# Graph network of four layers: opening spreads moved off TensorE, attention scores in fp32, last layer norm reordered

**Profiler page.** How to read it: one execution, slowest core, us unless ns; L and a number is a source line. 1 busy time by engine, 2 the same in 40 slices (tenths; PEclk the granted TensorE clock), 3 DMA queues, 4 the chain that set the end, 5 groups by cost and what they waited for, 6 DMA issues and landing times.

```text
span 297.8 us, 4758 instructions; the slowest of 8 cores (295.9 to 297.8 us)
## 1 busy us (share of the span) xinstructions
PE 286.3 (96%) x1676; PEld 251.6 (84%) x1676; DVE 200.6 (67%) x591; ACT 124.7 (42%) x265; POOL 84.8 (28%) x93
## 2 busy tenths in 40 slices
PE   4999999999999999999999999999999999999990
PEld 3589888888888888888888888898989898899990
DVE  5884686768677654766761244758778888787764
ACT  4451423233324636544432256353225344366552
POOL 3160021121120349844810036513104040311102
PEclk9999999999999999999999999999999999999997
DMA  7997579400400500513541000000000000001112
GB/s 172 309 330 215 101 202 242 128 0 16 128 0 2 117 27 0 141 35 110 141 98 45 0 2 0 0 2 1 0 2 1 2 0 0 2 1 37 70 73 106
DMA packets 14051, 21.30 MB, mean 72 GB/s; under 512 B 3399, under 2 KB 4167, under 8 KB 14028
## 3 DMA queue, kind: packets, MB, share of 16 engines
q1 hardware_dynamic: 13872, 20.85, 25.0%
q10 hardware_dynamic: 156, 0.14, 0.2%
HBM read 18.89 MB, written 2.10 MB: 70 GB/s over the span
## 4 chain that ended last, share of the span: by engine, by line
PE 93%; DVE 3%; DMA 1%; ACT 1%; issue 0%; DVEq 0%
PE bank L432 60%; PE bank L661 8%; PE bank L560 7%; PE bank L447 5%; PE bank L636 4%; PE bank L426 2%; DMA edge_rows<-in_L_gnn_aw_dram 1%; PE bank L684 1%; PE bank L455 1%; DVE hidden_rows L1336 1%; DVE xs L1392 1%; PE bank L735 1%; PE bank L525 1%; PE bank L685 0%; ACT xs L839 0%; PE bank L730 0%
## 5 line engine op out<-in xcount | busy, mean ns | idle before, releaser
L432 PE MATMUL bank<-w_hop_q_v_qk,featT 128*128 128x320 f32 (+1 forms) x288 | 57.3, 345 | 0.0
L432 PEld LDWEIGHTS bank<-w_hop_q_v_qk,featT 128*128 128x128 f32 x288 | 45.4, 188 | 3.6
L432 PE MATMUL bank<-w_hop_edge_gcn,featT 128*128 128x256 f32 (+2 forms) x288 | 48.0, 321 | 0.0
L432 PE MATMUL bank<-w_gcn_v,featT 128*128 128x512 f32 x192 | 47.5, 396 | 0.0
L1089 DVE TENSOR_TENSOR featT<-bank,featT 128x512 fp32r<-128x512 f32 x40 | 27.3, 687 | 28.4 <-ACT featT L825 28.2
L379 POOL TENSOR_TENSOR cols<-cols 128x1 f32<-128x1 f32 x32 | 18.0, 563 | 97.1 <-DVE cols L1109 97.1
L432 PEld LDWEIGHTS bank<-w_hop_edge_gcn,featT 128*128 128x128 f32 x288 | 41.6, 190 | 3.8
L432 PEld LDWEIGHTS bank<-w_gcn_v,featT 128*128 128x128 f32 x192 | 35.1, 188 | 6.8
L825 ACT ACTIVATE nodes<-bank 128x512 fp32r<-128x512 f32 (+1 forms) x25 | 14.5, 579 | 49.0 <-PE bank L432 19.6
L839 ACT ACTIVATE xs<-xs,cols 128x512 f32<-128x512 f32 (+1 forms) x32 | 25.2, 802 | 22.5 <-DVE cols L1114 22.5
L825 ACT ACTIVATE featT<-bank 128x512 fp32r<-128x512 f32 x40 | 23.4, 590 | 13.1 <-PE bank L560 12.1
(11 more groups left out here) (137 smaller groups left out, 434.9 us busy)
## 6 DMA issues: line engine op xcount, KB each, us to landing
raw<-in_L_gnn_Wk_dram SPq DMA_DIRECT2D x12, 256.0 KB, 6.9
raw<-in_L_gnn_W_dram SPq DMA_DIRECT2D x12, 256.0 KB, 5.7
xT_raw<-in_xT_dram SPq DMA_DIRECT2D x8, 256.0 KB, 5.0
xs<-in_x_dram SPq DMA_DIRECT2D x8, 256.0 KB, 5.9
out_dram<-xs SPq DMA_DIRECT2D x7, 256.0 KB, 2.0
raw<-in_L_gnn_Wv_dram SPq DMA_DIRECT2D x4, 256.0 KB, 7.3
raw<-in_L_gnn_Wq_w_dram SPq DMA_DIRECT2D x4, 256.0 KB, 4.1
raw<-in_L_gnn_Wk_w_dram SPq DMA_DIRECT2D x4, 256.0 KB, 3.9
```

What stands on the lines that cost most here:

```text
L432: last = mm(dst, featT[:, f % IN_FLIGHT, a, c, :], w[:, b, c, cols], start=c == 0 and i == 0, stop=stop and c == C - 1 and i == 2)
```

**Timings so far.**

| | before |
|---|---|
| time, median of 3 runs | 299.52 us (299.04 to 302.28) |
| profiled execution, its own time | 299.61 us |
| its span, slowest core (cores 295.9 to 297.8) | 297.8 us |
| PE busy | 286.3 us, 96% |
| DVE busy | 200.6 us, 67% |
| ACT busy | 124.7 us, 42% |
| POOL busy | 84.8 us, 28% |
| mean granted TensorE clock of the cores | 0.992 to 0.996 |
| share of PE in the chain that ended last | 93% |
| of it: aggregation matmuls L560, fp32, 24 times four of 128x128 | 7% |

**Reference program.**

```python
# layer 0: graph attention with three hops
Xw = X @ Wv + bv
sj, si = Xw @ aw[:d, 0], Xw @ aw[d:, 0]
e = leaky_relu(sj[:, None, :] + si[:, :, None] + ab[0], 0.2)
alpha = A * exp(e); transition = alpha / (sum(alpha, -1) + 1e-12)
for k in range(3):
    H = H + Xk @ Wk[k] + bk[k]
    Xk = transition @ Xk
x = layernorm(x + relu(H))
# layer 1: three graph convolutions, adj @ (x @ W) + b
x = layernorm(x + gcn(x, adj))
# layer 2: attention over the graph's edges
q, k, v = x @ Wq.T + bq, x @ Wk.T + bk, x @ Wv.T + bv
w = adj * exp(q @ k.T); x = layernorm(x + (w / sum(w)) @ v)
# layer 3: gated sum
q, k = split(x @ W_qk.T); v = x @ W_v.T
g = softmax(sum((q @ k.T) / 8 * adj, -1), over nodes); x = layernorm(x + g * v)
```

**Modification.**

- Opening: the order of the first memsets is changed; the warm-up waits for `ones` alone and has seven matmuls; the load of the edge vectors is issued one load earlier. GpSimd adds the two edge vectors, multiplies by the bias row and sums the three hop bias rows, on one partition. ScalarE reduces the product row and adds the last bias. Two DMAs spread the results from SBUF to SBUF. The two matmuls L461 and L465, their evictions and VectorE's dot products are gone.
- Layer 2: the query is evicted once, in fp32, and the turned x is first copied from PSUM to SBUF rows in fp32, then split from there. The scores are one fp32 matmul per chunk (128 columns) in place of two fp32r ones (256 and 128 columns). ScalarE's exponential reads PSUM, in two halves; VectorE's second eviction of the query and its sum of the scores are gone.
- End: ScalarE takes the statistics of the third pair from the end in two passes over its rows. VectorE takes those of the last pair in one instruction of 512 columns in place of two. ScalarE normalises 192 columns of the last pair in place of 256, VectorE the rest.

```diff
--- before.py
+++ after.py
@@ -44,7 +44,8 @@
     SCALE3 = float(E3) ** -0.5
     HALVES = (slice(0, N), slice(N, P))
     IN_FLIGHT = 4
-    WARM_UP = 4
+    WARM_UP = 7
+    EDGE_PRODUCT_ROW, HOP_BIAS_ROW = 2, 4
     GROUP_SLOTS = GCN_STEPS * IN_FLIGHT
     SLOTS = PAIRS * GCN_STEPS
     assert 2 * N == P and D == 512 and 2 * E3 == P and PAIRS == 2 * IN_FLIGHT
@@ -79,10 +80,10 @@
             raw.append(sb("raw3", [P, C, D], stack=early))
         with ExitStack() as early:
             bias_gcn = [sb("bias_gcn1", [P, D], stack=early), sb("bias_gcn2", [P, D], stack=early)]
-        q2T = sb("q2T", [P, 2, C, 2 * P], F32R)
+        q2T = sb("q2T", [P, 2, C, 2 * P])
         rw_partial = sb("rw_partial", [P, D])
-        hop_rows = sb("hop_rows", [3, D])
+        hop_row = sb("hop_row", [1, 3, D])
         edge_bias_row = sb("edge_bias_row", [1, D + LINE])
         edge_raw = sb("edge_raw", [P, C, LINE // C])[:, :, 0:EDGE_COLS]
         qk3_raw = sb("qk3_raw", [P, C, P])
...
@@ -159,14 +159,17 @@
         x3T_ps, weight3_ps, value3_ps, rest3_ps = bank[3], bank[5:7], [bank[0], bank[4]], [bank[1], bank[7], bank[2]]
         FIRST3 = (D + 2 * E3) // 2
         REST3 = D - FIRST3
-        ACT_COLS = D // 2
+        ACT_COLS = FIRST3 - P
         def x2T_ps(p):
             return bank[5] if p == 1 else bank[3]
         def scores_of(p):
-            return scores_ps[p % 2][:, 0:2 * P].rearrange("p (a n) -> p a n", a=2)
+            return scores_ps[p % 2][:, 0:P]
+
+        def x2T_of(p):
+            return hidden_rows[:, p % IN_FLIGHT, :]
         def probsT_ps(p):
             return scores_ps[p % 2][:, 0:P]
...
@@ -312,6 +322,8 @@
             load_x(0)
             wait_split(sp, HOP0)
             load(GCN1)
+            sp.wait_ge(s["pool_rows"], HOP_BIAS_ROW)
+            sp.dma_start(bias_hop[:], hop_row[0:1, 0:1, :].broadcast_to([1, P, D])).then_inc(s["hop_bias_loaded"], 16)
             load_xT(4)
             load_x(1)
             sp.wait_ge(s["pool_const"], 3)
@@ -375,10 +387,28 @@
                     .then_inc(s["w_lo_pool"], 1)
             def inv_std(layer, p):
-                pool.wait_ge(s_vareps[layer], p + 1)
+                if layer == LAYERS - 1 and p == TWO_PASS:
+                    pool.wait_ge(s["two_pass_var"], 1)
+                else:
+                    pool.wait_ge(s_vareps[layer], by_vector(layer, p))
                 nc.gpsimd.tensor_tensor(rstd[layer][p], var_eps[layer][p], minus_half, ALU.pow) \
                     .then_inc(s_rstd[layer], 1)
+            pool_rows = [0]
+
+            def link(ins):
+
+                pool_rows[0] += 1
+                ins.then_inc(s["pool_rows"], 1)
+                pool.wait_ge(s["pool_rows"], pool_rows[0])
+
+            product = rw_partial[0:1, :]
+            pool.wait_ge(s["aw_loaded"], 16)
+            link(nc.gpsimd.tensor_tensor(product, edge_rows[0:1, 0:D], edge_rows[0:1, D:], ALU.add))
+            pool.wait_ge(s["rows_loaded"], 16 * 3)
+            link(nc.gpsimd.tensor_tensor(product, product, edge_bias_row[0:1, 0:D], ALU.mult))
+            link(nc.gpsimd.tensor_tensor(hop_row[0:1, 0, :], hop_row[0:1, 0, :], hop_row[0:1, 1, :], ALU.add))
+            link(nc.gpsimd.tensor_tensor(hop_row[0:1, 0, :], hop_row[0:1, 0, :], hop_row[0:1, 2, :], ALU.add))
             for c in range(C):
                 low_chunk(HOP1, c)
             low_chunk(HOP2, 0)
@@ -450,19 +480,11 @@
             def broadcast_edge_vectors():
+                pe.wait_ge(s["first_row_ready"], 1)
                 pe.wait_ge(s["aw_loaded"], 16)
                 for a in range(2):
                     mm(aw_ps[a], first_row[:], edge_rows[:, a * D:(a + 1) * D], start=True, stop=True) \
                         .then_inc(s["rows_mm"], 1)
-
-            def sum_hop_biases():
-                pe.wait_ge(s["ones_ready"], 1)
-                pe.wait_ge(s["rows_loaded"], 16 * 3)
-                mm(bias_hop_ps, ones[0:3, :], hop_rows[0:3, :], start=True, stop=True).then_inc(s["rows_mm"], 1)
-
-            def broadcast_edge_const():
-                pe.wait_ge(s["edge_sums"], 1)
-                mm(edge_const_ps, ones[0:1, :], sums[0:1, 3:4], start=True, stop=True).then_inc(s["rows_mm"], 1)
             def wait_x0T(p):
                 pe.wait_ge(s["x0T_hi"], p + 1)
@@ -476,10 +498,6 @@
                         if c == 0:
                             wait_x0T(p)
                         rows_chunk(hop0_ps[p], p, w_hop0, c, stop=False)
-                        if c == 0 and p == 0:
-                            sum_hop_biases()
-                    if c == HALF - 1:
-                        broadcast_edge_const()
             def first_hop1():
                 for c in range(C):
...
@@ -578,9 +594,9 @@
                 rows_times(step_ps[k % 3], k, (w_gcn1, w_gcn2, w_gcn3)[slot_step(k)], before_chunk=before_chunk) \
                     .then_inc(s["step_mm"], 1)
-            pe.wait_ge(s["tables"], 3)
+            pe.wait_ge(s["ones_ready"], 1)
             for _ in range(WARM_UP):
-                mm(bank[2][:, 0:P], first_row[:], first_row[:], start=True, stop=True)
+                mm(bank[2][:, 0:P], ones[:], ones[:], start=True, stop=True)
             broadcast_edge_vectors()
             first_hop0()
             first_hop1()
...
@@ -676,13 +692,12 @@
             def scores(p):
                 wait(pe, s["probsT_lo"], p - 1)
-                pe.wait_ge(s["q2T_hi"], C * (p // 2 + 1))
-                pe.wait_ge(s["q2T_lo"], C * (p // 2 + 1))
+                pe.wait_ge(s["q2T_rows"], C * (p // 2 + 1))
+                pe.wait_ge(s["x2T_rows"], p + 1)
                 rows = slice(p % 2 * P, (p % 2 + 1) * P)
-                dst, xT = scores_of(p), featT[:, p % IN_FLIGHT]
                 for c in range(C):
-                    mm(dst, q2T[:, H, c, rows], xT[:, :, c, :], start=c == 0, stop=False)
-                    last = mm(dst[:, 0, :], q2T[:, L, c, rows], xT[:, H, c, :], start=False, stop=c == C - 1)
+                    last = mm(scores_of(p), q2T[:, p // 2 % 2, c, rows], chunks(x2T_of(p))[:, c, :],
+                              start=c == 0, stop=c == C - 1)
                 last.then_inc(s["scores_mm"], 1)
             def turn_probs(p):
...
@@ -873,20 +891,26 @@
                 act.dma_start(dst, b.rearrange("(a n) -> a n", a=1)).then_inc(loaded, 16)
             load_row(edge_bias_row[0:1, 0:D], bv0, s["rows_loaded"])
+            act.wait_ge(s["tables"], 2)
+            act.dma_start(edge_rows[0:1, :], aw0.rearrange("n b -> b n")).then_inc(s["aw_loaded"], 16)
             load_row(edge_bias_row[0:1, D:D + 1], ab0, s["rows_loaded"])
-            act.wait_ge(s["tables"], 3)
-            act.dma_start(edge_rows[0:1, :], aw0.rearrange("n b -> b n")).then_inc(s["aw_loaded"], 16)
-            act.dma_start(hop_rows[:], bk0).then_inc(s["rows_loaded"], 16)
+            act.dma_start(hop_row[:], bk0.rearrange("(o k) n -> o k n", o=1)).then_inc(s["rows_loaded"], 16)
             x0T_high(0)
             high_chunk(HOP0, 0)
             x0T_high(1)
             for c in range(1, C):
                 high_chunk(HOP0, c)
-            high(bias_hop[:], bias_hop_ps, s["rows_mm"], 3, s["rows_out"])
-            high_chunk(HOP1, 0)
-            high(edge_const, edge_const_ps, s["rows_mm"], 4, s["rows_out"])
-            for c in range(1, C):
+            for c in range(C):
                 high_chunk(HOP1, c)
+                if c == HALF - 1:
+                    act.wait_ge(s["pool_rows"], EDGE_PRODUCT_ROW)
+                    product = rw_partial[0:1, :]
+                    nc.scalar.activation(product, product, ACT.Copy, accum_out=sums[0:1, 1:2]).then_inc(s["edge_sums"], 1)
+                    act.wait_ge(s["edge_sums"], 1)
+                    nc.scalar.activation(sums[0:1, 3:4], sums[0:1, 1:2], ACT.Identity,
+                                         bias=edge_bias_row[0:1, D:D + 1]).then_inc(s["edge_sums"], 1)
+                    act.wait_ge(s["edge_sums"], 2)
+                    act.dma_start(edge_const, sums[0:1, 3:4].unsqueeze(1).broadcast_to([1, P, 1])).then_inc(s["edge_const_loaded"], 16)
             for c in range(C):
                 high_chunk(HOP2, c)
             x0T_high(2)
@@ -939,20 +963,23 @@
             def x2T_high(p):
-                high(feat(p, H), chunks(x2T_ps(p)), s["x2T_mm"], p + 1, s["x2T_hi"])
-
-            def query_high(g, j):
+                high(x2T_of(p), x2T_ps(p), s["x2T_mm"], p + 1, s["x2T_rows"])
+                high(feat(p, H), chunks(x2T_of(p)), s["x2T_rows"], p + 1, s["x2T_hi"])
+
+            def query_out(g, j):
                 act.wait_ge(s["q2T_mm"], C * g + j + 1)
-                nc.scalar.activation(q2T[:, H, j, :], q2_ps[j % 2][:, 0:2 * P], ACT.Identity,
-                                     bias=kb_col[:, j:j + 1]).then_inc(s["q2T_hi"], 1)
+                nc.scalar.activation(q2T[:, g % 2, j, :], q2_ps[j % 2][:, 0:2 * P], ACT.Identity,
```

(123 more changed lines are left out.)

**Predicted.** The prediction took TensorE, busy 96% of the span, to bound the kernel. It summed 299.5 - 1.6 (opening) - 1.1 (layer 2) - 0.7 (end) = 296.1 us, range 294.4 to 298.1 us.

**Outcome.** Faster: a run takes 0.61% less time than it did.

The changed kernel takes 298.43 us, median of 22 runs, against 299.78 us for the kernel before, also 22 runs; the ratio is 0.9939, 95% interval [0.9915, 0.9963], about 1.8 us or 0.6% faster. The medians differ by 1.35 us. Forecast were 296.1 us and a range of 294.4 to 298.1 us.

What follows compares the result with a forecast made beforehand.

Steps and rivals of the forecast that it cites:

- The sign: Whole kernel: faster; by over 1% given 0.58, within 1% 0.37, slower by over 1% 0.05.
- the three places of gain: Opening 1.6 us, layer 2 about 1.1 us, and the end 0.7 us.
- The opening's 1.6 us: Opening: bias sum (1.05 us) and edge constant (0.31 us) leave TensorE's chain, edge vectors land about 0.25 us earlier; 1.6 us taken.
- Layer 2's 1.1 us: Layer 2: cheaper fp32 scores and the removed wait for VectorE save about 1.1 us over four groups.
- a cap: Opening: last low chunks of hop 2 weights are done only at 22.1 us, close to TensorE's start on them at 22.68 us.
- The warm-up, forecast as a possible help under the cap: Opening: the longer warm-up may also quicken the two broadcasts that follow; no size of its own.
- 2.0 us of scores and a wait behind them: Layer 2 before the change: two pairs' scores take 2.0 us, with a short wait for VectorE behind them.
- the 0.3 us a group: Layer 2: fp32 scores at 1.74 us for two pairs, with the gap, save 0.3 us in each of four groups.
- The end, forecast 0.7 us: End: VectorE loses one statistics of 0.68 us and that pair's moments but still awaits the last gated sum; 0.7 us.
- The way to end slower: Eight pairs: ScalarE's second copy and exponential on TensorE's path cost 7.6 us, giving 303.7 us; slower by over 1% given 0.05.
- The slack behind the value product: Layer 2: ScalarE's added PSUM to SBUF copy has slack behind the value product; no size given.

**Why the prediction was wrong.**

The sign was right and the three places of gain were found, but each size was too large: 3.4 us were forecast, 1.8 us by the ratio (1.35 us by the medians) came, and the time of 298.43 us lies above the range's end of 298.1 us. Two steps failed most. The opening's 1.6 us were the margin of one core, taken for that of the slowest of eight, and 0.9 us came. Layer 2's 1.1 us took a wait of the first group of pairs for one of all four, and a matmul saving from first start to last end for one in the steady flow; 0.39 us came.

The main cause of the gain that did come is in two about equal halves. Layer 2 and the end together give 0.9 us: from the first edge broadcast, the matmul that closes the opening's work, to the end the cores take 269.91 us with the old opening put back into the changed kernel and 270.01 us in the changed kernel, against 270.90 us before. The opening gives the other 0.9 us on the average core: with the new opening alone the mean of all core spans is 296.5 us against 297.4 us. About 0.4 us of that is the absence of single cores that come 3 us late: without these the mean before is 297.0 us. As the slowest core sets the time, they weigh more in the ratio: 6 of the 22 runs of before stood at 302.1 to 303.7 us, and without them its mean is 299.4 us, 1.1 us above the changed kernel's 298.35 us.

**The opening, forecast 1.6 us.** The forecast named a cap, the time at which the last hop 2 weights are ready, and worked it out on the slowest core of one execution, where the first edge broadcast began at 27.2 us. On that core it came even 1.8 us sooner in the changed kernel's profiled execution, at 25.4 us. But the eight cores of before were at 25.0 to 27.0 us. Those at 25.0 and 25.1 us were at the cap already: their 36 hop 2 matmuls took 5.06 and 5.33 us and not the 4.5 us of a free run. Core 0 at 26.0 us waited 1.0 us for its own late load. The time is the slowest core's, and after the change the slowest is another one: 26.1 us, held by the second pair's turned x, landed at 7.74 us, and by VectorE's low parts (the subtractions that complete a split) of 1.5 and 1.7 us. The step that failed was to take one core's margin for the margin of the maximum of eight.

The cap lay where the forecast had it, and the loads of the late weight chunks set it in the main. The changed kernel comes near it but is not held by it: TensorE works without a gap from 12.9 to 14.2 us on, on all eight cores. With GpSimd's sums left out, VectorE is free by 10.6 us and TensorE reaches hop 2 at 20.1 us on most cores, but then needs 5.1 to 5.3 us for it, and the first edge broadcast still came at 25.35 us on average against 25.44 us. What the prediction left out is that GpSimd's one-row sums slow VectorE: low parts of 128x512 take mostly 1.3 to 1.8 us and not 0.69 us while they run. That cost about 0.3 us of the mean core span (295.15 us without the sums, 295.51 us with them).

The Trainium skill, page SBUF — State Buffer, section "SBUF: two separate sides", describes such a conflict: a port pair that VectorE and GpSimd share, locked for a whole instruction when VectorE has two SBUF inputs and GpSimd reads SBUF. The trace agrees: no low part takes longer than its own 0.69 us and one whole GpSimd addition of 1.26 us together, 1.95 us, and the edge vectors' products, with one input in PSUM, stay at 0.69 us beside GpSimd's weight parts.

**The warm-up, forecast as a possible help under the cap.** A small help is what came: with four warm-up matmuls in the changed kernel in place of seven the mean core span is 295.8 us and not 295.5 us. With the longer warm-up alone on the kernel before it is 297.5 us against 297.4 us, so no gain showed there.

**Layer 2, forecast 1.1 us, measured 0.39 us.** The forecast read one group of two pairs, found 2.0 us of scores and a wait behind them, and took both times four. The wait is in the first group only. There VectorE's row product took 1.80 us and not 0.68 us, as it began beside a GpSimd addition of 1.29 us, and held up the low part that the next turn waited for:

```profile
201.06 1.80 DVE L1336 CUSTOM_DVE_ANT_0 hidden_rows<-xs,rw_row 128x512 f32<-128x512 f32 x1
```

In the changed kernel that wait is gone, and in that group the second pair's value product starts 5.33 us after the first pair's and no longer 5.71 us. In the later groups it is 5.30, 5.30 and 5.37 us against 5.37 us each. For the scores themselves the 2.0 us ran from the first start to the last end; in the steady flow a chunk took 0.23 us before, 1.84 us for two pairs, and takes 0.224 us in fp32, 1.79 us, where 0.217 us and 1.74 us were forecast. So the mis-sized term is the 0.3 us a group: it was 0.38 us once, and from the first value product to the last the whole saving is 0.53 us, of which some 0.15 us is given back outside that stretch.

**The end, forecast 0.7 us, measured 0.45 us.** VectorE did lose a statistics of 0.68 us and its moments. But then it waited 0.39 us for TensorE's products ahead of a gated sum of the second last pair, where it had not waited before, so part of what was taken off came back as idle time.

**The way to end slower** was ScalarE's second copy of the turned x and its second exponential coming onto TensorE's path, 7.6 us. They did not: from the first query to the last gate broadcast the cores take 94.26 us against 94.65 us, with ScalarE 9.7 us busier in all. The slack behind the value product was read rightly.

**What is settled and what is open.** That the late cores, over 299 us, belong to the old opening is shown by counts: 37 of 320 with the kernel before, 8 of 88 with only the opening put back, 7 of 96 with only the warm-up lengthened, and 0 of 280 with the new opening in any form, 128 of these run beside the kernel before that had the 37. Why it has none is only argued: its TensorE chain is 1.36 us shorter, has no place where VectorE's dot products hold it up, and has waits of 0.7 to 2.3 us in it that can take up a delay. The one late core that was profiled, with only the warm-up lengthened, worked at half the clock from 8 to 18 us and has a mean granted clock of 0.978. The late cores of the kernel before have 0.994 to 0.996, no less than its others, so a stretch like that is not their cause. None of them was profiled, and what made them late is open.

**What to carry to other kernels.**

When all cores run the same program and the slowest sets the time, read the stretch on every core before a gain in it is summed: here the opening differed by 2 us between cores and the rest by less than 0.5 us, and the page showed the one core with the most to gain. A wait read in one round of a loop is multiplied only after two more rounds have been looked at. And work moved to GpSimd is not free for VectorE: one row of 512 costs GpSimd 1.26 us and can add 1 us to a VectorE operation with two SBUF inputs beside it.

**What the runs showed of the hardware.**

- One row of 512 costs GpSimd as much as 128 rows: 1.26 us for 1x512 in fp32, 1.29 us for 128x512.
- VectorE and GpSimd slow each other: with four GpSimd row additions put beside it, an addition of two single numbers on VectorE went from 0.15 to 1.10 us, and each row addition took 2.1 us and not 1.26 us.
- TensorE at full clock soon after the start is no state that lasts: after 3.4 us of warm-up, 2.2 us of idling and 1.4 us of work, one core had a granted clock of 0.50 (1.2 GHz) from 8 to 18 us while it worked without a gap, and in one execution with the new opening alone three of eight cores fell to 0.50 to 0.59 between 12 and 14 us. These three closed the opening at 26.0 to 27.2 us and the other five at 24.8 to 25.5 us, about 1.4 us apart on average; the core with the 10 us stretch came 3 us behind the next latest.
